# Both layer norms applied to the tiles by ScalarE (scale and shift per row) in place of VectorE

### Which function is being tuned?

```python
h = silu(patches @ W1 + b1) @ W2 + b2             # 196 image rows, then joined with 512 text rows
h = h + attn(_layernorm(h))                       # in-projection 256 -> 768, 3-tap convolution, gates,
                                                  # long convolution through an FFT, out-projection
h = h + ffn(_layernorm(h), gamma, beta, ...)      # its own layer norm, 256 -> 1024, SiLU, 1024 -> 256

def _layernorm(x, axis=-1, eps=1e-05):
    m = jnp.mean(x, axis=axis, keepdims=True)
    v = jnp.var(x, axis=axis, keepdims=True)
    return (x - m) / jnp.sqrt(v + eps)

def ffn(x, ln_gamma, ln_beta, ...):
    residual = x
    mu = jnp.mean(x, axis=-1, keepdims=True)
    var = jnp.mean(jnp.square(x - mu), axis=-1, keepdims=True)
    h = (x - mu) * jax.lax.rsqrt(var + EPS) * ln_gamma + ln_beta
    y = jax.nn.silu(h @ w1 + fc1_bias)
    return residual + 0.5 * (y @ w2 + fc2_bias)
```

### What was edited?

The six `tensor_scalar` operations of each norm on VectorE, which compute (x - mean) * rs, become six activations on ScalarE, which compute rs * x + shift. VectorE computes the shift, -mean * rs, for all rows in one small operation for the second norm and two for the first. In ScalarE's queue `apply2(c)` stands after `patches(i)` and ahead of `zt_high(c)`, and `apply1(i)` after `silu(c, 0, 5)` and ahead of `xt_high(i)`.

```diff
--- before.py
+++ after.py
@@ -148,6 +148,8 @@
         self.rs2_done = sem("rs2_done")
         self.ln2_done = sem("ln2_done")
         self.coef_done = sem("coef_done")
+        self.sh1_done = sem("sh1_done")
+        self.sh2_done = sem("sh2_done")
         self.res_norm_done = sem("res_norm_done")
 
         self.zt_ready = sem("zt_ready")
@@ -228,6 +230,8 @@
         va2 = sb("va2", [T, 2, NT])
         rs2 = sb("rs2", [T, 2, NT])
         coef = sb("coef", [T, 2, NT])
+        sh1 = sb("sh1", [T, NT])
+        sh2 = sb("sh2", [T, NT])
 
         at_column, view = 0, {}
         for name, width in SMALL.items():
@@ -704,6 +708,21 @@
                     A(xt[:, 0, :, 2 + j * BL:2 + (j + 1) * BL],
                       bk[:, j, 0:2 * BL].rearrange("p (k t) -> p k t", k=2), ACT.Copy).then_inc(s.xt_hi, 1)
 
+            def apply1(i):
+                act.wait_ge(s.zt_ready, 3 * i)
+                for t in range(NT):
+                    if t in (0, 2):
+                        act.wait_ge(s.sh1_done, 2 * i + (1 if t == 0 else 2))
+                    A(ln[:, t, :], h[:, t, :], ACT.Identity, scale=rs1[:, t:t + 1], bias=sh1[:, t:t + 1]
+                      ).then_inc(s.ln1_done, 1)
+
+            def apply2(c):
+                act.wait_ge(s.xt_ready, 3 * c + 3)
+                act.wait_ge(s.sh2_done, c + 1)
+                for t in range(NT):
+                    A(ln[:, t, :], h2[:, t, :], ACT.Identity, scale=rs2[:, 1, t:t + 1], bias=sh2[:, t:t + 1]
+                      ).then_inc(s.ln2_done, 1)
+
             def last_tap(i, back, lo, hi):
                 if lo == 0:
                     act.wait_ge(s.y_done, 6 * i)
@@ -761,6 +780,7 @@
                     rows(0)
                 act.wait_ge(s.kraw_ready, n + 1)
                 spectrum_out(n, 4 + n % 4, s.kraw_done)
+            apply1(0)
             xt_high(0)
             act.wait_ge(s.gbias_done, 6)
             last_tap(0, False, 0, 12)
@@ -802,6 +822,7 @@
                 if front:
                     patches(i)
                 if back:
+                    apply2(c)
                     zt_high(c)
                 if front:
                     rows(i)
@@ -809,6 +830,7 @@
                     act.wait_ge(s.f2_ready, 3 * c)
                     silu(c, 0, 5)
                 if front:
+                    apply1(i)
                     xt_high(i)
                 if back:
                     silu(c, 5, 7)
@@ -982,17 +1004,18 @@
                 v.tensor_scalar(va2[:, 1, :], mv2[:, :, 1], 1.0 + EPS, EPS * EPS, ALU.mult, ALU.add
                                 ).then_inc(s.va2_done, 1)
 
-            def apply2(c):
+            def shift(out, mv, rs, done):
+
+                v.scalar_tensor_tensor(out=out, in0=mv, scalar=-1.0, in1=rs, op0=ALU.mult, op1=ALU.mult
+                                       ).then_inc(done, 1)
+
+            def shift2(c):
                 dve.wait_ge(s.rs2_done, 2 * c + 1)
-                dve.wait_ge(s.xt_ready, 3 * c + 3)
-                for t in range(NT):
-                    v.tensor_scalar(ln[:, t, :], h2[:, t, :], mv2[:, t, 0:1], rs2[:, 1, t:t + 1],
-                                    ALU.subtract, ALU.mult).then_inc(s.ln2_done, 1)
+                shift(sh2[:], mv2[:, :, 0], rs2[:, 1, :], s.sh2_done)
 
                 dve.wait_ge(s.rs2_done, 2 * c + 2)
                 v.tensor_scalar(coef[:, 0, :], rs2[:, 0, :], 1.0, None, ALU.add).then_inc(s.coef_done, 1)
-                v.scalar_tensor_tensor(out=coef[:, 1, :], in0=mv2[:, :, 0], scalar=-1.0, in1=rs2[:, 0, :],
-                                       op0=ALU.mult, op1=ALU.mult).then_inc(s.coef_done, 1)
+                shift(coef[:, 1, :], mv2[:, :, 0], rs2[:, 0, :], s.coef_done)
 
             def norm1(i):
                 for t in range(NT):
@@ -1001,15 +1024,10 @@
                 moments(i, mv1, s.st1_done, s.mv1_done)
                 v.tensor_scalar(va1[:], mv1[:, :, 1], EPS, None, ALU.add).then_inc(s.va1_done, 1)
 
-            def apply1(i):
-                dve.wait_ge(s.rs1_done, 2 * i + 1)
-                dve.wait_ge(s.zt_ready, 3 * i)
-                dve.wait_ge(s.ln2_done, 6 * i)
-                for t in range(NT):
-                    if t == 2:
-                        dve.wait_ge(s.rs1_done, 2 * i + 2)
-                    v.tensor_scalar(ln[:, t, :], h[:, t, :], mv1[:, t, 0:1], rs1[:, t:t + 1],
-                                    ALU.subtract, ALU.mult).then_inc(s.ln1_done, 1)
+            def shift1(i):
+                for n, (lo, hi) in enumerate(((0, 2), (2, NT))):
+                    dve.wait_ge(s.rs1_done, 2 * i + n + 1)
+                    shift(sh1[:, lo:hi], mv1[:, lo:hi, 0], rs1[:, lo:hi], s.sh1_done)
 
             def xt_low(i):
                 for j in range(3):
@@ -1111,12 +1129,12 @@
                 if front:
                     onehot(i)
                 if back:
-                    apply2(c)
+                    shift2(c)
                     zt_low(c)
                 if front:
                     norm1(i)
                 if front:
-                    apply1(i)
+                    shift1(i)
                     xt_low(i)
                     taps(i)
                     vt_low(i)
@@ -1144,7 +1162,7 @@
             onehot(0)
             norm1(0)
             filter_spectrum(0)
-            apply1(0)
+            shift1(0)
             xt_low(0)
             filter_spectrum(1)
             dve.wait_ge(s.gbias_done, 6)
```

### What does the profiler show before the change?

How to read it: one execution, slowest core, us unless ns; L and a number is a source line. 1 busy time by engine, 2 the same in 40 slices (tenths; PEclk the granted TensorE clock), 3 DMA queues, 4 the chain that set the end, 5 groups by cost and what they waited for, 6 DMA issues and landing times.

```text
span 776.6 us, 11181 instructions
## 1 busy us (share of the span) xinstructions
PE 732.2 (94%) x4112; PEld 664.7 (86%) x4112; DVE 558.4 (72%) x1034; ACT 252.6 (33%) x455; POOL 74.9 (10%) x56
## 2 busy tenths in 40 slices
PE   7878864999999999999999999999999999999898
PEld 5767663898899898999999899989899999989797
DVE  8897597885967596677778596759667777859600
ACT  1305310272206430463027220643055302731141
POOL 0300111110010100210011001010021001100100
PEclk9959877999999999999999999999999999999999
DMA  9500004000100010000100010001000000000000
GB/s 227 196 2 0 1 1 146 8 1 1 44 27 6 1 45 13 19 0 12 44 19 0 0 43 26 5 0 43 13 19 0 22 34 12 0 12 0 21 17 26
DMA packets 9930, 21.53 MB, mean 28 GB/s; under 512 B 855, under 2 KB 6851, under 8 KB 9270
## 3 DMA queue, kind: packets, MB, share of 16 engines
q1 hardware_dynamic: 9544, 19.98, 8.3%
q10 hardware_dynamic: 366, 1.27, 0.6%
HBM read 15.42 MB, written 5.80 MB: 27 GB/s over the span
## 4 chain that ended last, share of the span: by engine, by line
issue 54%; PE 19%; DVE 10%; POOL 4%; ACT 1%; POOLq 0%; DVEq 0%; ACTq 0%
PE banks L530 5%; PE banks L516 5%; DVE uc L1040 3%; PE banks L445 2%; POOL rs L1194 2%; PE banks L473 2%; POOL rs L1198 2%; PE banks L420 1%; PE banks L487 1%; PE banks L386 1%; DVE uc L1043 1%; DVE xf L1074 1%; DVE ln L1066 1%; DVE ln L1011 1%; ACT uc L713 1%
## 5 line engine op out<-in xcount | busy, mean ns | idle before, releaser
L530 PE MATMUL banks<-fc,at 128*118 128x256 f32 x768 | 173.1, 379 | 0.0
L530 PEld LDWEIGHTS banks<-fc,at 128*118 128x118 f32 x768 | 137.4, 182 | 23.7
L516 PE MATMUL banks<-zt,fc 128*128 128x354 f32 x768 | 130.7, 324 | 0.7 <-DVE zt L1025 0.7
L516 PEld LDWEIGHTS banks<-zt,fc 128*128 128x128 f32 x768 | 123.7, 188 | 1.2 <-DVE zt L1025 0.9
L473 PE MATMUL banks<-idft,xf 118*128 118x236 f32 x384 | 84.2, 378 | 16.8 <-DVE xf L1075 16.8
L445 PE MATMUL banks<-xt,win 128*128 128x356 f32 x576 | 97.4, 326 | 0.8 <-issue 0.7
L783 ACT ACTIVATE at<-banks,small 128x354 f32<-128x354 f32 x128 | 71.2, 556 | 82.4 <-PE banks L516 82.4
L445 PEld LDWEIGHTS banks<-xt,win 128*128 128x128 f32 x576 | 94.1, 188 | 2.2 <-issue 2.1
L473 PEld LDWEIGHTS banks<-idft,xf 118*128 118x128 f32 x384 | 75.8, 200 | 21.8 <-DVE xf L1075 11.1
L386 PE MATMUL banks<-vt,dft 118*118 118x512 f32 (+1 forms) x432 | 83.7, 352 | 3.9 <-DVE vt L855 2.3
L386 PEld LDWEIGHTS banks<-vt,dft 118*118 118x118 f32 x432 | 69.5, 189 | 17.3 <-DVE vt L855 2.6
(11 more groups left out here) (121 smaller groups left out, 869.3 us busy)
## 6 DMA issues: line engine op xcount, KB each, us to landing
out<-res SPq DMA_DIRECT2D x21, 236.0 KB
xp<-in_x SPq DMA_DIRECT2D x8, 588.0 KB, 4.3
setup<-in_fc_q SPq DMA_DIRECT2D x2, 1024.0 KB, 4.8
setup<-in_fc_scales SPq DMA_DIRECT2D x2, 1024.0 KB, 7.4
proj<-in_proj SPq DMA_DIRECT2D x2, 635.2 KB, 15.1
ids<-in_ids SPq DMA_DIRECT2D x8, 128.0 KB, 6.8
w<-in_w SPq DMA_DIRECT2D x1, 768.0 KB, 11.8
vf<-in_win SPq DMA_DIRECT2D x1, 768.0 KB, 18.4
```

Of the source, the lines that this page charges most:

```text
L516: o = mm(bk[:, up_bank(u), 0:CH], fc1[:, wp, k, m * 128:(m + 1) * 128], zt[:, xq, k, ch * CH:(ch + 1) * CH], start=(k == 0 and (wp, xq) == ...
L530: mm(bk[0:T, down_bank(t), (t % 2) * D:(t % 2 + 1) * D], at[:, 8 * (t // 3) + k, (t % 3) * T:(t % 3 + 1) * T], fc2[:, k, :], start=(k == 0 ...
```

### How fast was the old version?

| | before |
|---|---|
| time, median of 3 runs | 777.89 us (774.69 to 778.12) |
| the profiled execution's own time, and its span | 778.41 us, 776.6 us |
| TensorE busy | 732.2 us (94%) |
| VectorE busy | 558.4 us (72%) |
| ScalarE busy | 252.6 us (33%) |
| GpSimd busy | 74.9 us (10%) |
| granted TensorE clock, mean | 0.969 |

### Did it help?

Change in run time: +8.2%.

The changed kernel takes 839.57 us (median of 4 runs, 838.87 to 842.52) against 776.61 us for the kernel before on the same chip: 63 us slower, ratio 1.0819 with a 95% interval of 1.078 to 1.0859. The prediction was 819.5 us with a range of 810 to 828, so the direction was right and the time lies outside the range.

A forecast was written before the change was run, and what follows sets the result against it. TensorE was taken to bound the kernel, so waits add to the end: 39 us from seven items plus about 1.2 us at each end, together 41 to 42 us, gave 819.5 us, with a range of 810 to 828.

The forecast's parts named there:

- TensorE is the bound, and an item has no idle time to hide a wait: Inside an item: TensorE busy 85.74 of 86.00 us, so any added wait lengthens the end; VectorE's freed time is worth nothing.
- The second norm's tiles come 3.2 us late, behind the patch activations: Second norm: six activations start after patch activations end at 400.32, end near 403.4; TensorE is 3.2 us late.
- The first norm's tiles cost 2.4 us behind the fifth SiLU: First norm: six activations after the fifth SiLU end near 412.3, turns near 412.85 against 410.42 today: 2.4 us more.
- Seven items times 5.6 us: Loop's seven items with both norms: 7 x (3.2 + 2.4) = 39 us added.
- 1.2 us at either end, for the first item's first norm and the last item's second norm: Both ends, TensorE already waiting on the tiles: about 1.2 us each through slower cadence and the added hop.
- The other side, that the stalls would be covered (777 us): Stalls mostly covered by earlier patch activations or VectorE's freed 4 us per item: about 777 us; within 0.5% given 0.03.

### Why the direction was right and the size too small

**The main cause.** The change puts the norms' tile operations into ScalarE's in-order queue, behind activations that themselves wait for matmuls; so the tiles come late, TensorE stands still for them twice in each item, and behind these waits its clock falls. The whole costs 63 us (776.6 to 839.6). Keeping VectorE and only holding its tile operations back to about the same places, in the seven steps with both norms, took the kernel from 777.2 to 822.3 us: lateness alone, with the lower clock that follows it, costs some 45 us, whichever engine does the work. Filling TensorE's waits in these steps with matmuls that nobody reads, with the tiles as late as ever, gave 821.6 us in place of 839.6: 18 us are the clock and not the waits. The two figures cut the same 63 us in different ways and don't add up.

**TensorE is the bound, and an item has no idle time to hide a wait: right.** It was busy 85.74 of 86.00 us. The 28.4 us that VectorE got back brought nothing that could be seen: outside the stretches around the two norms an item took 76.32 us, before 76.17.

**The second norm's tiles come 3.2 us late, behind the patch activations: right, for the wait.** The stretch meant here runs from the end of the patch matmuls to the first up-projection. The six activations take 3.05 us (forecast 3.0) and begin right behind the patch activations. With them moved ahead of the patch activations, the stretch fell from 8.66 to 4.92 us, against 4.20 in the kernel before, and the kernel took 819.1 us. With the waits filled and the clock at 1.00, the stretch took 7.39 us, 3.19 more than before.

**The first norm's tiles cost 2.4 us behind the fifth SiLU: right, for the wait.** With the waits filled the stretch from the end of the fifth up-projection group to the first gate matmul took 6.07 us, 2.37 more than before. With the first norm alone on ScalarE and nothing filled, one item had its clock at 1.00 all through this stretch; it took 6.07 us too, and the item 86.45 us, 2.4 more than before.

**Seven items times 5.6 us: this term failed.** It took the stall to be worth the wait and let all that follows run at its old speed. The two stretches grew by 4.46 and 3.64 us, and an item by 8.25 (92.32 against 84.07 us). In the trace the granted clock is 1.00 during the second norm's wait of 1.80 us and 0.65 in the 4.82 us behind it, and the same four matmuls for the image rows take 1.83 us instead of 1.03. The term was 39 us and measured 56 us, 7 x 8.0, from the loop's first patch matmuls to the last bias matmul ahead of the final item's second norm (590.0 us became 646.2). With the clock kept up by the filling, the item took 5.57 us more than before, which is the forecast of 5.6. The page "TensorE: Matmul & The Clock Gate" of the Trainium skill, section "What's actually happening", tells of a gate with two states, 1.2 and 2.4 GHz, of which the slow one is the default and activity lifts it. The trace agrees on two levels: in the first item ten gate matmuls behind the wait took 3.31 us, 0.33 us each, where 43 took 7.55 us before, 0.18 us each. A mean of 0.65 over a stretch can then be a mix of the two.

**1.2 us at either end, for the first item's first norm and the last item's second norm: too small as well.** Up to the loop's first patch matmuls the changed kernel was 4.2 us later (145.54 against 141.38), of which 0.8 had arisen before the norm (the row copies ahead of it began at 62.34 against 61.55). From the last bias matmul ahead of the final item's norm to the end it took 3.7 us longer (48.9 against 45.2). Here too the clock had part: in the kernel before the granted clock was 1.00 from 68 to 80 us and from 732 to 745 us, in the changed one 0.69 from 69 to 80 us and 0.76 from 792 to 806 us. The ends make 7.0 us without the 0.8, where 2.4 were forecast. Together with the term above, 56 + 7 = 63 us. The start's share is loose by a microsecond or two: in the other traces the loop's first patch matmuls began at 140.19 and 141.42 us where VectorE applied the first norm and at 142.81 to 145.00 us where ScalarE did. The filling touched neither end, so the clock's part there is not among the 18 us.

**The range.** It ran to 828 us and so left 8.5 us for all that the sum did not hold. A low clock behind the new waits was not among the ways in which the time could end elsewhere, though the page before showed levels of 5 to 8 tenths in its early slices, where TensorE also stood still.

**The other side, that the stalls would be covered (777 us)** had no part: the items outside the two stretches became no shorter (76.32 us against 76.17).

### What carries over to other kernels?

Before work is moved to an idle engine, read what stands ahead of it in that engine's queue and what those instructions wait for; a share of 33% busy says nothing about when the engine gets to the new work. If TensorE is the bound and then has to wait, price the wait twice: its length, and the slower clock that can follow it, which here added 18 us to the 44 that were left with the waits filled. When the source of a lower clock is in doubt, useless matmuls of the right length in the wait can settle it, but their length has to be read from a row of the same form first: a float32 matmul of 196 columns stood as two of 0.17 us in the trace, and a first filling sized by one of them was twice too long and hid the effect (841.4 us).

### What did the runs show of the hardware that was not expected?

- Behind waits of TensorE of 1.80 us, with two of some 0.4 us between the transposes that follow, the granted clock fell to 0.65 over the next 4.82 us, in which TensorE was busy for 4.33. Before, TensorE was busy for 3.44 of 3.70 us around the first norm and for all of the 4.20 us around the second, and the clock stayed at 1.00.
- It does not happen after each such wait. With the first norm alone on ScalarE, the same three waits (1.62, 0.43 and about 0.4 us) were followed by twelve matmuls in 3.69 us in one item and in 2.18 us in the next, with the item 1.5 us shorter. And in the last item of the kernel before, with a wait of 1.52 us ahead of all twelve transposes and one of 0.72 us behind them, the clock stayed at 1.00. What decides was not tried.
- The tile operation is dearer on ScalarE: six of 118 x 256 with scale and bias per row took 3.05 us, one 0.59; VectorE took 2.03 us for six and 0.41 for one. What this is worth in the kernel was not measured by itself: it is part of the 18 us between the kernel with VectorE held back and the changed one.
